# A selective scan's sum over states on TensorE: one step behind the scan, one tile per slot

### What does this kernel compute?

```python
A = -jnp.exp(A_log)
def step(h, inp):
    dt_t, B_t, C_t, x_t = inp
    h = h * jnp.exp(dt_t[..., None] * A) + (dt_t * x_t)[..., None] * B_t[:, None, :]
    return (h, jnp.einsum('nds,ns->nd', h, C_t))
_, ys = jax.lax.scan(step, h0, (dt..., Bs..., Cs..., xc...))
y = ys.transpose(1, 0, 2) + xc * D
y = y * jax.nn.silu(z)
return y @ out_proj_W.T
```

### What was edited?

The sum over the states runs one step behind the scan (Y_LAG 1) where it ran two behind. Its first tile stays in the odd slot behind the broadcast of the step ahead; its second tile goes to the next even slot, ahead of that slot's other work. Each tile signals by itself, so those who wait on the signal count two a step. The slots of skip, gate, projection and keep are unchanged.

```diff
-        def scan_pe_y(pe, n):
+        def scan_pe_y(pe, n, t):
...
-            for t in range(DT_T):
-                ins = nc.tensor.matmul(PY[:, t, :], ident[:], hs[:, n % NH, t, :], start=(s == 0), stop=(s == DS - 1))
-            ins.then_inc(S("scan_y"), 1)
+            nc.tensor.matmul(PY[:, t, :], ident[:], hs[:, n % NH, t, :], start=(s == 0), stop=(s == DS - 1)) \
+              .then_inc(S("scan_y"), 1)
...
-                dve.wait_ge(S("scan_y"), n - NH + 1)
+                dve.wait_ge(S("scan_y"), DT_T * (n - NH + 1))
...
-            dve.wait_ge(S("scan_y"), DS * (k + 1))
+            dve.wait_ge(S("scan_y"), DT_T * DS * (k + 1))
...
-        Y_LAG, SKIP_LAG, GATE_LAG, OUT_LAG, KEEP_LAG = 2, 3, 3, 4, 5
+        Y_LAG, SKIP_LAG, GATE_LAG, OUT_LAG, KEEP_LAG = 1, 3, 3, 4, 5
...
                 if 0 <= n - Y_LAG < STEPS:
-                    scan_pe_y(pe, n - Y_LAG)
+                    scan_pe_y(pe, n - Y_LAG, 0)
                 if unit_end(n, OUT_LAG) is not None:
                     scan_pe_out(pe, unit_end(n, OUT_LAG))
+            elif 0 <= n - 1 - Y_LAG < STEPS:
+                scan_pe_y(pe, n - 1 - Y_LAG, 1)
```

### Where does the old version spend its time?

The page is one execution under the profiler, slowest core; times in us unless marked ns, Lnnn a source line. Parts: engine busy times, 40 slices in busy tenths (PEclk is TensorE's granted clock), DMA queues, the critical chain, the costliest instruction groups (busy, mean ns, idle before and its releaser), DMA issues. The chain is left out here.

```text
span 18136.6 us, 142616 instructions
## 1 busy us (share of the span) xinstructions
PE 13584.1 (75%) x45110; PEld 5718.9 (32%) x45110; DVE 14399.1 (79%) x13816; ACT 8834.3 (49%) x13377; POOL 10868.2 (60%) x6179
## 2 busy tenths in 40 slices
PE   6777777777777777777777777777777777777776
PEld 2323233232333232332323332323323233323232
DVE  5788777888778888778887788887788877888875
ACT  4445444445444454545444444545454444445453
POOL 3666655666556666556665566665566655666655
PEclk8888888888888888888888888888888888888887
DMA  1121111212111211112121112111121211221111
GB/s 51 57 67 61 61 59 55 67 62 66 60 58 59 65 62 60 59 57 67 61 66 58 55 63 66 62 59 60 56 67 62 65 59 53 66 65 63 59 60 49
DMA packets 393170, 1099.24 MB, mean 61 GB/s; under 512 B 59507, under 2 KB 116597, under 8 KB 392231
## 3 DMA queue, kind: packets, MB, share of 16 engines
q1 hardware_dynamic: 392361, 1089.18, 18.5%
HBM read 930.35 MB, written 46.33 MB: 54 GB/s over the span
## 5 line engine op out<-in xcount | busy, mean ns | idle before, releaser
L823 POOL TENSOR_TENSOR hs<-hs,cc 128x1024 f32<-128x1024 f32 x3072 | 7312.5, 2381 | 3408.2 <-DVE hs L810 3284.1
L769 PE MATMUL PY<-hs,ident 128*128 128x512 f32 x12288 | 7111.8, 709 | 274.0 <-POOL hs L823 199.9
L787 ACT ACTIVATE da<-dt,neg_a 128x512 f32<-128x512 f32 x6144 | 4083.0, 714 | 6003.5 <-DVE hs L810 5139.5
L797 DVE TENSOR_TENSOR PD<-u,PBB 128x1024 f32<-128x1024 f32 x3072 | 3763.0, 1225 | 1387.0 <-PE PBB L759 1244.5
L810 DVE TENSOR_TENSOR_SCAN hs<-da,carry,PD 128x512 f32<-128x512 f32 x3072 | 3761.0, 1266 | 187.8 <-DVE PD L797 135.3
L810 DVE TENSOR_TENSOR_SCAN hs<-da,PD 128x512 f32<-128x512 f32 x3072 | 3575.1, 1205 | 138.0 <-ACT da L787 17.7
L769 PEld LDWEIGHTS PY<-hs,ident 128*128 128x128 f32 x12288 | 2720.0, 224 | 2739.5 <-issue 2186.3
L759 PE MATMUL PBB<-bc_s,sel 96*128 96x512 bf16 x3072 | 1348.0, 439 | 2529.4 <-DVE PD L797 2316.1
L819 POOL COPY carry<-hs 128x2 f32<-128x2 f32 x1536 | 340.8, 222 | 3405.2 <-DVE hs L810 3403.7
L759 PEld LDWEIGHTS PBB<-bc_s,sel 96*128 96x128 bf16 x3072 | 311.5, 101 | 4375.0 <-DVE PD L797 3500.7
L303 ACT ACT_TABLE_LOAD x293 | 375.9, 1283 | 966.7 <-issue 919.8
(11 more groups left out here) (210 smaller groups left out, 15424.7 us busy)
## 6 DMA issues: line engine op xcount, KB each, us to landing
cc<-c_rows SPq DMA_DIRECT2D x1536, 512.0 KB, 3.7
work<-f_rows SPq DMA_DIRECT2D x396, 256.0 KB, 4.0
work<-xp SPq DMA_DIRECT2D x396, 54.0 KB, 1.9
f_rows<-work SPq DMA_DIRECT2D x33, 416.0 KB
st<-xn SPq DMA_DIRECT2D x99, 128.0 KB, 2.4
x_back<-x_kept SPq DMA_DIRECT2D x33, 384.0 KB, 4.2
f_rows<-work SPq DMA_DIRECT2D x33, 384.0 KB
sq<-zc SPq DMA_DIRECT2D x396, 32.0 KB, 1.9
```

The source lines that it names most:

```text
L769: ins = nc.tensor.matmul(PY[:, t, :], ident[:], hs[:, n % NH, t, :], start=(s == 0), stop=(s == DS - 1))
L787: ins = nc.scalar.activation(da[:, n % NS, t, :], dt[:, t, half(hf)], ACT.Exp, scale=neg_a[:, t, s:s + 1])
L797: nc.vector.tensor_tensor(PD[:], u[:, :, half(hf)], PBB[:].unsqueeze(1).broadcast_to([128, DT_T, HALF]), ALU.mult) \
L823: nc.gpsimd.tensor_tensor(hs[:, n % NH], hs[:, n % NH], cc[:, q % NC, n % PER].unsqueeze(1).broadcast_to([128, DT_T, HALF]), ALU.mult).the ...
```

### How fast was the old version?

| | before |
|---|---|
| median of three runs | 18130.66 us |
| profiled execution, its own time | 18138.37 us |
| span of its trace | 18136.6 us |
| TensorE matmul (PE) busy | 13584.1 us (75%) |
| VectorE (DVE) busy | 14399.1 us (79%) |
| ScalarE (ACT) busy | 8834.3 us (49%) |
| GpSimd (POOL) busy | 10868.2 us (60%) |
| granted TensorE clock, mean | 0.853 |

### Faster or slower?

Slower: a run takes 3.4% more time than it did.

The kernel got slower: 18800.69 us after (median of four runs) against 18138.93 us (median of four, the three of before among them), a ratio of 1.0342 with a 95% interval of 1.0259 to 1.0424. The ratio is that of the means, and its interval is wide because one of the four runs of before took 18358.53 us and the others 18103.85 to 18147.21 us. Between the medians the loss is 662 us, or 20.7 us for each of 32 images. The prediction was 18066 us.

A forecast was written before the change was run, and what follows sets the result against it. The prediction took the kernel as bound by VectorE's scan and its handing back and forth with TensorE; -140, -60, +90 and +45 us gave -65 us, so 18066 us, range 17930 to 18250 us.

The forecast's parts named there:

- A late broadcast stays as late: Between two broadcasts on TensorE still lies one pair of tiles, so a broadcast late because TensorE is full gets no later.
- The wait for the newest product: Each sum on TensorE needs GpSimd's product of the step just before: 0.40 us in 1120 cases, charged at +45 us.
- the step that the next broadcast can't be hit: On TensorE the next broadcast can't start before VectorE's next input, so only a tenth of some 450 us was charged.
- strongest way to the other side: GpSimd late at unit ends, TensorE standing in the sum, half of 450 us reaching VectorE: about 18250 us.
- The gains: Three terms: VectorE's wait for PY -140 us, TensorE's wait for ScalarE -60 us, the output projection +90 us.
- the skip term's wait for PY: A unit's last sum comes earlier, so most of VectorE's 214.4 us wait for PY goes: about -140 us.
- a tile that fills a wait for ScalarE: A tile behind the first slot's other matmuls lets them start 0.94 us sooner and fills TensorE's wait: -60 us.
- the output projection: A tile falls behind its wait for GpSimd (192 cases), delaying the next broadcast by up to 0.94 us: +90 us.

### Why was the prediction wrong?

The main cause of the loss of 662 us is the lag of one step itself, through two waits that it puts in front of the broadcasts in TensorE's queue. The larger is one the prediction did not see at all: the first sum of each unit now waits for the skip term of the unit before. With this one sum put a step later and everything else as changed, the kernel took 18343.83 us instead of 18800.69 us, 457 us less. The second is the wait of every sum for GpSimd's product of the step just before. With both waits taken away (each unit's first sum where it was, and every sum on the product of the step before the right one, so that the sums are of other data), the kernel took 18078.62 us, less than the 18144.94 us of the kernel before beside it.

Point by point:

- **A late broadcast stays as late (wrong).** The prediction argued that between two broadcasts there is still one pair of tiles, so TensorE's work ahead of a broadcast is the same. The work is, but the waits are not. VectorE's wait for the broadcast rose from 1244.5 to 2274.1 us in the trace, with the same matmuls between.

- **The missing term: PY between two units (the step that failed most).** The prediction counted what the earlier last sum of a unit does for the skip term (-140 us), and put at nothing, without saying so, what the skip term does to the next unit's first sum. PY has one buffer, the first sum needs it read, and the diff moved the sums by a step and left the skip term in its slot. In the second unit of an image TensorE stood 2.93 us there with the attention's matmuls and the next broadcast behind; the step from the third to the fourth input rose from 4.93 to 10.98 us on average, and over six units these steps, from the third input to the fourth, make 15.3 of the 20.9 us by which an image got longer. With the first sum later, VectorE's idle time before the fourth input was 4 us in the whole span instead of 524 us.

- **The wait for the newest product (right in kind, mis-sized).** The prediction saw it, took the 0.40 us of one step for 1120 steps, and charged 45 us, a tenth of these 450 us, since the next broadcast has to wait for VectorE's next input in any case. Added to the kernel without either wait, this one cost 265 us (18343.83 against 18078.62 us). Taken alone from the change, by letting every sum read the product of the step before the right one, it gave 310 us back (18490.73 us). TensorE's idle time in front of the sums for it rose from 199.9 to 1320.8 us, in 986 waits of 1.34 us on the mean. What failed here is the step that the next broadcast can't be hit: it can when GpSimd is late. As with the first wait, the price sits in few steps. Beside the kernel whose sums read the older product, an image after the change is 9.0 us longer, and 7.3 us of this lie in four steps near the units' edges: the first of the fourth and the fifth unit, the second of the sixth, and the last of the fourth (with the older product each of them was as long as in the kernel before). This is the first of them, at the start of an image's fourth unit after the change, where GpSimd had just finished three instructions for that unit; from this step's input at 9137.64 to the next, at 9144.25, went 6.61 us, where the kernel before took 4.65 us on the mean:

```profile
9137.53 2.34 POOL L822 TENSOR_TENSOR hs<-hs,cc 128x1024 f32<-128x1024 f32 x1
...
9139.93 3.78 PE L768 MATMUL PY<-hs,ident 128*128 128x512 f32 x4 [2.43 <-POOL hs L822]
...
9143.50 0.63 PE L759 MATMUL PBB<-bc_s,sel 96*128 96x512 bf16 x1
...
9144.25 1.23 DVE L796 TENSOR_TENSOR PD<-u,PBB 128x1024 f32<-128x1024 f32 x1 [1.88 <-PE PBB L759]
```

  The prediction's strongest way to the other side named this mechanism (GpSimd behind at unit ends, TensorE standing in the sum), and priced it at half of 450 us, 225 us, near the 265 to 310 us measured; with the skip term unseen, even that way ended at 18250 us, 550 us short.

- **No clock term (missed).** The prediction took all matmuls at their old durations. After the change TensorE's busy time is 809 us longer with the same matmuls, and the granted clock 0.816 instead of 0.853. Behind the 2.93 us wait it was 0.53, that is, mostly at 1.2 instead of 2.4 GHz, and the same groups of matmuls were 1.71 us apart instead of 0.87 us. The Trainium skill says of this clock in "TensorE: Matmul & The Clock Gate", section "What's actually happening": "the default state is throttled, and activity releases the throttle". The trace agrees: with eight redundant matmuls put in front of that wait the clock there was 1.00, and VectorE's wait behind it 3.50 instead of 6.60 us. As a whole that run took 18779.49 us, with a mean clock of 0.814 to 0.820 in its four runs, hardly other than after the change (0.814 to 0.817). A lower mean clock by itself is not the cause: with both waits taken away it was 0.836, still below the kernel before, and nothing was lost. So the clock is a part of the price behind the waits.

- **The gains (right in sign, their sum a little too large).** The prediction put -140 us on the skip term's wait for PY, -60 us on a tile that fills a wait for ScalarE, and +90 us on the output projection, together -110 us. The kernel with both waits taken away ran at a ratio of 0.9958 to before, with an interval of 0.9941 to 0.9975, which is 45 to 107 us less. After the change the skip term's wait for PY was 106 us shorter (214.4 to 108.5 us). The three terms were not measured apart.

- **The split.** With both tiles left in one slot and the lag of one kept, the kernel took 18812.76 us, 12 us from the change. It neither helps nor harms.

What stays open: when only the first sum was put a step earlier in the kernel before, it cost 167 us and not 457 us. The old unit's last sum still stood ahead of it there and seems to have covered part of the wait (349 us of TensorE's idle time before the first sums against 654 us). The price of each wait thus depends on the other edits, and the shares above (457 or 412 us, and 310 or 265 us) depend on the order in which they are taken away. How much of each is the lower clock was not settled.

### What carries over to other kernels?

Before a consumer is moved a step closer to its producer, look for every wait that the moved instruction carries, at the seams of the loop too: a single-buffered accumulator has to be read out before its first write, and that reader has to move along or the first write has to stay. In an engine's own order the cost of a wait isn't the wait but what stands behind it, here the broadcast that feeds VectorE (a wait of 2.93 us on TensorE, 6.60 us of standing on VectorE); that TensorE was idle for 25% of the span did not pay for it. A sum of average waits misses a loss that sits in one step of sixteen, so read the timeline at a unit's edge before pricing a lag.

### What did the runs show of the hardware that I had not expected?

A lower mean clock and a longer busy time of TensorE need not show in the kernel's time. The kernel with both waits taken away had a granted clock of 0.836 against 0.853 before, and TensorE was busy for 13909.8 us against 13584.1 us; it was 66 us faster. The change without its split had 0.836 as well, against 0.816 with it, and took the same time within 12 us. In the one place that was followed closely, in an image's second unit, the clock cost time where matmuls stood between a wait and the next broadcast; the other places were not followed.
